# A graph network on one core: layer 0's table of run sums laid out block, partition, tile

## The edit

For layer 0 alone the row of edge (tile t, partition p) of block k is stored at k*1024 + p*8 + t and no longer at k*1024 + t*128 + p, so the eight rows of a partition are one run of 4,608 bytes in HBM. The load of the last rows is done in 14 small loads instead of two, and the node gather uses its own index, which VectorE makes from `end_ix` with five more operations on 128x25 integers. The gathers of carries, and layers 1 and 3, keep their addresses. Cut to its core:

```diff
+        y0_ix = sb("y0_ix", [P, NB], I32)
+        def lane_rows(table, k):
+            return table[k * TPB * P:(k + 1) * TPB * P, :].rearrange("(p t) w -> p t w", t=TPB)
 def sp_store_sums(e, L, k, layers):
-            e.dma_start(edge_rows(y_rows[L], k), ybuf[s][:, :, 0:W_Y[L]]).then_inc(g.d_y[s], 16)
+            to = lane_rows(y_rows[L], k) if L == 0 else edge_rows(y_rows[L], k)
+            e.dma_start(to, ybuf[s][:, :, 0:W_Y[L]]).then_inc(g.d_y[s], 16)
 def sp_join(e, L, j, phase, layers):
+            if L == 0:
+                q_ = P // TPB
+                lasts = y_rows[L].rearrange("(k e) w -> k e w", e=TPB * P)[:, (P - 1) * TPB:, :]
+                for t in range(TPB):
+                    e.dma_start(LR[t:P:TPB, 0:TC - 1, :], lasts[0:(TC - 1) * q_, t, :].rearrange("(c q) w -> q c w", q=q_)).then_inc(g.d_ends, 16)
+                    e.dma_start(LR[t:REST:TPB, TC - 1, :], lasts[(TC - 1) * q_:NBLK, t, :]).then_inc(g.d_ends, 16)
+            else:
                 lasts = y_rows[L].rearrange("(t e) w -> t e w", e=P)[:, P - 1, :]
                 (the two loads of before)
 def pool_join(e, L, j, phase, layers):
+            y_ix = y0_ix if L == 0 else end_ix
-                pool_gather(e, YE[:, b, :], y_rows[L], end_ix[:, b:b + 1], g.d_nodeg)
+                pool_gather(e, YE[:, b, :], y_rows[L], y_ix[:, b:b + 1], g.d_nodeg)
 def dve_positions(e, own, near):
             own.step(e.tensor_copy(end_ix[:, :], lastp))
+            own.step(e.tensor_scalar(tile_ix[:, :], end_ix[:, :], P - 1, 3, ALU.bitwise_and, ALU.logical_shift_left))
+            own.step(e.tensor_scalar(y0_ix[:, :], end_ix[:, :], -TPB * P, None, ALU.bitwise_and))
+            own.step(e.tensor_tensor(y0_ix[:, :], y0_ix[:, :], tile_ix[:, :], ALU.bitwise_or))
+            own.step(e.tensor_scalar(tile_ix[:, :], end_ix[:, :], 7, TPB - 1, ALU.arith_shift_right, ALU.bitwise_and))
+            own.step(e.tensor_tensor(y0_ix[:, :], y0_ix[:, :], tile_ix[:, :], ALU.bitwise_or))
 def pe_join(e, L, nh, u, phase):
-            e.wait_ge(g.d_ends, 32 * (u + 1))
+            e.wait_ge(g.d_ends, 32 * (TPB + u))
```

More of the change, by code:

```diff
@@ L1043, in sp_join @@
             e.wait_ge(g.dve_through, phase)
-            lasts = y_rows[L].rearrange("(t e) w -> t e w", e=P)[:, P - 1, :]
-            e.dma_start(LR[:, 0:TC - 1, :], lasts[0:(TC - 1) * P, :].rearrange("(c p) w -> p c w", p=P)).then_inc(g.d_ends, 16)
-            e.dma_start(LR[0:REST, TC - 1, :], lasts[(TC - 1) * P:TT, :]).then_inc(g.d_ends, 16)
+            if L == 0:
[5 more added lines that the diff above has]
+            else:
+                lasts = y_rows[L].rearrange("(t e) w -> t e w", e=P)[:, P - 1, :]
+                e.dma_start(LR[:, 0:TC - 1, :], lasts[0:(TC - 1) * P, :].rearrange("(c p) w -> p c w", p=P)).then_inc(g.d_ends, 16)
+                e.dma_start(LR[0:REST, TC - 1, :], lasts[(TC - 1) * P:TT, :]).then_inc(g.d_ends, 16)
             e.wait_ge(g.join_back, 6 * (j + 1) if L != 3 else 14)
```

## The program it belongs to

```python
logits = alpha * euclid + (1.0 - alpha) * hyp
seg_max = jax.ops.segment_max(logits, dst, num_segments=n)
ex = jnp.exp(logits - seg_max[dst])
denom = jax.ops.segment_sum(ex, dst, num_segments=n)
attn = ex / denom[dst]
agg = jax.ops.segment_sum(v_src * attn[..., None], dst, num_segments=n).reshape(n, D)
```

## The kernel as it stood

| what | value |
|---|---|
| time, median of 3 (lowest to highest) | 4911.61 us (4906.73 to 4919.16) |
| profiled execution: its own time, its span | 4912.06 us, 4910.3 us |
| mean granted TensorE clock | 0.826 |
| busy: TensorE, VectorE, ScalarE, GpSimd | 70%, 70%, 44%, 34% of the span |
| DMA packets, bytes | 397013, 550.64 MB |

### Its profile

One profiled execution on the slowest core, in us unless ns is written; L12 is line 12 of the kernel. 1 busy time (PEld: TensorE's weight loads), 2 busy tenths in 40 slices (PEclk: granted clock), 3 DMA queues, 4 the chain that ended last, 5 costly groups with the idle time before them and its releaser, 6 DMA issues.

```text
span 4910.3 us, 86325 instructions
## 1 busy us (share of the span) xinstructions
PE 3439.4 (70%) x31243; PEld 2879.2 (59%) x31243; DVE 3430.4 (70%) x6835; ACT 2175.9 (44%) x6347; POOL 1677.6 (34%) x2078
## 2 busy tenths in 40 slices
PE   2367666666777777622666556887869999959996
PEld 1245444444555555421666546886559999959996
DVE  5567665555666666544999878787676666679998
ACT  2345444444544444312888645666112222224443
POOL 0344344443444444320000013000025555528884
PEclk7677777777777777766777778998889999979998
DMA  5655555556555555301000022111324444413332
GB/s 119 187 174 162 161 161 168 153 158 150 172 173 172 173 174 174 116 24 35 9 12 11 13 65 83 46 42 49 136 90 127 123 126 123 126 45 124 127 129 72
DMA packets 397013, 550.64 MB, mean 112 GB/s; under 512 B 80169, under 2 KB 311275, under 8 KB 396443
## 3 DMA queue, kind: packets, MB, share of 16 engines
q1 hardware_dynamic: 342427, 380.67, 25.8%
q0 software_dynamic: 54144, 164.25, 11.6%
HBM read 433.68 MB, written 111.07 MB: 111 GB/s over the span
## 4 chain that ended last, share of the span: by engine, by line
PE 42%; DVE 20%; ACT 12%; another core or an unknown queue 11%; issue 10%; DMA 3%; SPq 2%; POOL 0%; ACTq 0%; DVEq 0%; POOLq 0%
PE psum L3745 4%; PE psum L2540 4%; PE psum L3761 3%; PE psum L3696 3%; PE psum L3694 3%; PE psum L2482 3%; PE psum L3048 2%; ACT arena_c L3011 2%; ACT arena_a L1395 2%; PE psum L3661 2%; PE psum L3720 2%; DVE arena_a L3241 2%; PE psum L2483 2%; PE psum L3743 2%
## 5 line engine op out<-in xcount | busy, mean ns | idle before, releaser
L1212 POOL DMA_INDIRECT arena_a<-src_table,src_tix x808 | 773.8, 958 | 1191.6 <-DVE arena_c L1885 815.0
L3465 POOL TENSOR_SCALAR node_hot<-arena_c 128x128 fp32r<-128x128 f32 x575 | 368.8, 652 | 901.5 <-DVE arena_c L3353 568.4
L3483 DVE SCALAR_TENSOR_TENSOR msg_parts<-psum,msg_parts 128x512 fp32r<-128x512 f32 (+2 forms) x644 | 426.1, 662 | 261.7 <-ACT msg_parts L3632 228.7
L3183 POOL TENSOR_SCALAR node_hot_dst<-arena_c 128x128 fp32r<-128x128 f32 x587 | 382.1, 666 | 124.0 <-DVE arena_c L3587 67.9
L3632 ACT ACTIVATE msg_parts<-psum 128x512 fp32r<-128x512 f32 (+2 forms) x325 | 186.2, 573 | 520.6 <-PE psum L3696 520.6
L3048 PE MATMUL psum<-arena_a,arena_c 128*128 128x150 f32 x1800 | 288.1, 330 | 174.0 <-ACT arena_c L3014 174.0
L3694 PE MATMUL psum<-arena_c,arena_a 128*128 128x128 bf16 x3675 | 406.4, 220 | 0.0
L3696 PE MATMUL psum<-arena_c,arena_a 128*128 128x128 bf16 x3675 | 406.4, 220 | 0.0
L3048 PEld LDWEIGHTS psum<-arena_a,arena_c 128*128 128x128 f32 x1800 | 282.5, 224 | 177.2 <-ACT arena_c L3014 177.2
L2532 PE MATMUL psum<-ident,arena_c 64*128 64x64 f32 x101 | 36.3, 359 | 482.0 <-ACT arena_c L1456 440.6
L1897 DVE TENSOR_TENSOR arena_a<-arena_a,psum 128x512 f32<-128x512 f32 x202 | 138.7, 687 | 331.2 <-remote 310.0
(11 more groups left out here) (604 smaller groups left out, 10869.2 us busy)
## 6 DMA issues: line engine op xcount, KB each, us to landing
y_rows<-arena_c SPq DMA_DIRECT2D x101, 576.0 KB
arena_a<-bucket_rows SPq DMA_DIRECT2D x150, 384.0 KB
arena_c<-near_keys SPq DMA_DIRECT2D x101, 256.0 KB
arena_b<-near_keys SPq DMA_DIRECT2D x101, 252.0 KB
arena_a<-bucket_rows SPq DMA_DIRECT2D x50, 448.0 KB
arena_a<-bucket_lists SPq DMA_DIRECT2D x25, 896.0 KB
pair_counts<-arena_c SPq DMA_DIRECT2D x25, 800.0 KB
arena_a<-bucket_lists SPq DMA_DIRECT2D x25, 704.0 KB
```

Of the source, the lines that this page charges most:

```text
L1212: e.indirect_dma_start(out_, None, table, bass.IndirectOffsetOnAxis(ap=idx, axis=0)).then_inc(sem, 16)
L3183: return e.tensor_scalar(node_hot3[at % RING_H][:, i, :], iota_row, dst_lo[:, b, t:t + 1], None, ALU.is_equal)
L3465: return e.tensor_scalar(node_hot[at % RING_M][:, i, :], iota_row, src_lo[:, b, 2 * k + j:2 * k + j + 1], None, ALU.is_equal)
L3483: e.scalar_tensor_tensor(out=to[:, 1, 0:nt, :], in0=bank[at % 4][:, 0:nt * P].rearrange("p (t f) -> p t f", f=P), scalar=0.0, in1=to[:, 0, ...
```

## Forecast, written ahead of the run

The prediction took TensorE at its granted clock to bound the loop (0 us gained). The join's +5 us, against a last store perhaps 0.5 us sooner and at most 1 us of hidden VectorE work, summed to +5 us: 4916 us, 4896 to 4926.

## On the chip

The kernel needs nearly the same time, 0.48% more.

The changed kernel takes 4934.75 us in the median (4928.95 to 4944.41, 10 runs), the kernel before 4910.93 us in the same series (4900.03 to 4919.16, 10 runs). The ratio is 1.0048, with a 95% interval of 1.0038 to 1.0059: about 24 us slower. The profiled execution of after took 4940.7 us, with a span of 4939.0 us.

What follows compares the result with a forecast made beforehand.

Steps and rivals of the forecast that it cites:

- The loop gains nothing: Layer 0's loop: TensorE at the granted clock binds it, so fewer, larger store packets bring 0 us.
- the waits with an unnamed releaser: Steady loop, ScalarE's and VectorE's longest waits: read as waits for matmuls, with TensorE running later than its modelled ends.
- The join costs 5 us: Layer 0's join: more loads of last rows delay the scan, carry table and carry gathers by about 5 us.
- first term: Join, loads of last rows: fourteen at 0.4 us each take about 5.8 us, where two are issued in 1.2 us.
- All move about 5 us later: Join, behind the loads: scan, carry table and carry gathers all start about 5 us later.
- The rival, 4892 us through a lighter DMA queue: Loop, first 900 us: fewer packets remove half of TensorE's lag, some 25 us; chance of over 0.3% faster 0.18.

## Afterwards

### Why the prediction was wrong

The forecast was 4916 us, with a range of 4896 to 4926 us, and a slowdown of over 0.3% had a chance of 0.13. The kernel took 4934.75 us, 0.48% more than before.

**The main cause.** Layer 0's join loads the last row of each tile in sixteen small loads instead of two; in the profiles the join lengthened by 23.5 us, and in the medians the kernel by 23.8 us. With the sixteen loads alone, in the old layout, the kernel took 4942.19 us against 4921.63 us before (ratio 1.0041, 1.0027 to 1.0055); with the new layout and two loads (which then read other rows, as many of them) it took 4920.92 us (ratio 1.0002, 0.9988 to 1.0016). Of the 23.5 us, 8.4 are the loads' own, and 15.1 come behind them, because the transposes start later beside GpSimd's gathers and their results arrive late.

**The loop gains nothing: right.** The forecast was 0 us for 101 stores with an eighth of the packets; the layout alone measured 0.2 parts in a thousand, within its interval. The reason given, that TensorE binds the loop at its granted clock, is at most a part of it. The trace of before has one late iteration without gathers, with 55 TensorE instructions where one with gathers has 57. It also has less of the rest: 18 and not 22 instructions on VectorE, 29 and not 33 on ScalarE, and fewer loads. Its windows, beside an iteration with eight gathers (columns: stretch, length, busy us of TensorE, its weight loads, VectorE, ScalarE, GpSimd, clock, DMA share, GB/s):

```profile
1984.00:2002.00 18.00, 12.39 (x57) 8.53 (x56) 11.05 (x22) 9.11 (x33) 7.62 (x9) 0.81 0.58 171
2019.31:2031.69 12.38, 11.14 (x55) 7.35 (x55) 9.15 (x18) 6.30 (x29) 0.00 (x0) 0.95 0.24 75
```

It takes 12.4 us and not 18.0. If the whole iteration scaled with the granted clock, 18.0 us at 0.81 would be 15.3 us at 0.95, so the clock leaves 3 us to something else, the gathers or the other work that is missing. And ScalarE's wait for TensorE's result behind the second group of products is nearly gone (timeline of before, the iterations with and without gathers):

```profile
2013.68 0.60 ACT L1453 ACTIVATE arena_b<-psum 128x512 f32<-128x512 f32 x1 [6.13 <-remote]
...
2027.08 0.60 ACT L1453 ACTIVATE arena_b<-psum 128x512 f32<-128x512 f32 x1 [0.42 <-PE psum L2527]
```

So the waits with an unnamed releaser were late matmul results, as I had read them, and probably late beside gathers. I read that lateness as TensorE's ordinary pace and never asked what it would do to transposes that move within the gathers' stretch. No experiment was made on the loop, and more than the gathers differs between the two iterations, so for the loop the part of the gathers is argued and not shown.

**The join costs 5 us: the step that failed.** Its first term was fourteen loads at 0.4 us each, put at 5.8 us in all (the product is 5.6), where the two loads of before took 1.2 us. The 0.4 us fits the first of those two (0.37 us); the second stood beside it with 0.74 us. There are sixteen, each with a strided destination (every eighth partition), and their issues stand 0.67 us apart: from the first at 2068.05 us to the last at 2078.16 us, and the transposes start 2.1 us after that. The stretch from the first issue grew from 3.8 to 12.2 us; the term was 8.4 us, not 5. The Trainium skill, page "DMA: Bandwidth & Descriptors", section "Bandwidth", says that transfers under 64 KB are dominated by their descriptors; in the trace eight loads of 54.0 KB and eight of 2.8 KB take three times as long as one of 432.0 KB and one of 22.5 KB, but most of that time is their issue one after the other, 10.8 of 12.2 us, and what descriptors have to do with it no run here shows.

**"All move about 5 us later": the larger error.** That took the scan behind the loads as a chain of fixed length, and so put the cost of its moving deeper into the gathers at nothing. From the first transpose to the carry store it went from 31.7 to 46.8 us, 15.1 us more. With two loads and TensorE merely held back by about 10.8 us the kernel already took 4935.81 us against 4916.40 us, and the copies of the transposes spread over 15.8 us instead of 4.1. With sixteen loads and the gathers held back until the copies were done, the copies took 4.0 us again. There TensorE had stood idle for 16.70 us ahead of them, as long as in the changed kernel (16.91 us), so its idleness is not the cause. What brings the lateness about is the gathers, shown by taking them away in time; by which path GpSimd's gathers hold up TensorE's results is open. The granted clock does not tell the cases apart: it was 0.50 at the transposes and behind them in before, and mostly so in the changed kernel.

The Trainium skill, page "SBUF — State Buffer", section "Who interferes with whom", gives TensorE ports of its own that it shares neither with GpSimd nor with DMAs. The runs here do not show which port or queue is involved, but they do not agree with a reading by which matmuls are untouched by gathers: 21.4 us of copies in the changed kernel with them, 4.0 us without.

**The rival, 4892 us through a lighter DMA queue.** It had a price from the slower pace between 200 and 1100 us, some 25 us for half of the lag; by its own two rates (2.79 and 3.00 instructions a microsecond over 900 us) half is about 32 us. The pace did not change with the packets: in that stretch TensorE got through 2560 instructions before and 2564 after, and the new layout alone made no difference in time. So whatever makes that stretch slower is not the store's packet count.

### What to carry to other kernels

A change of layout is paid where the data is read back: price the reader's DMAs one by one, by the issue distance that a load with the same kind of destination shows in the trace, and put them on the chain before counting what the writer gains. A wait for a matmul that the trace puts down to an unnamed releaser, while GpSimd runs indirect gathers, can be a sign that TensorE's results come late beside them; then a delay of a short chain through TensorE can cost more than its own length (19.4 us for 10.8 us here). Holding the gathers back until the transposes were copied made these quick again, but the kernel still took 4932.94 us against 4916.40 us, because the gathers then ended the join; an order that pays was not found. Where a store is off the path, an eighth of its packets is worth nothing: 90,354 packets fewer changed no time here.

### What the runs showed of the hardware

- Transposes of 128x8 fp32 whose results need about 1 us a group beside nothing, or in the first 9 us of a series of indirect gathers (before: first gather 2062.52 us, last copy done 2071.60 us), needed 4 to 10 us a group from about 16 us after the first gather on (after: first gather 2067.33 us, results at 2088.5, 2098.3 and 2102.5 us). With sixteen loads in the old layout and in a second execution of the changed kernel the gaps were within 1 us of these.
- The late results come at nearly the same distances from the first of the 25 gathers, whose last record ends 31 us after it: 21.2, 31.0 and 35.2 us in after, 22.2, 31.2 and 35.4 us in its second execution, 20.3, 30.1 and 35.0 us with sixteen loads in the old layout, 20.9, 24.5 and 30.8 us with TensorE held back and two loads. In before the last result ahead of the carry store came late too, by 1.93 us, and 35.2 us after the first gather. Nothing recorded there explains these moments.
- It is not the distance alone: where the node gathers began after the copies, a later group of transposes stood beside them 21 us after their start and waited 0.43 us at most. What tells the two apart is not settled.
- The granted clock rose to full for 3.4 us in the midst of the slow results of after and stayed at half in the run with the sixteen loads alone, with the same gaps in both.
- A DMA issue on SyncE took 0.37 to 0.39 us with 128 partitions as its destination and 0.47 to 0.74 us with 40 (the two loads, in the three kernels that have them); the sixteen with every eighth partition took 0.56 to 0.78 us each. The store whose rows lie as one run in HBM took 0.33 us to issue, against 0.38 us before.
